# Second feed-forward half: tokens of a batch laid out four to a partition instead of one in 128

## What was changed

In the second half (`nth` is 1) partition p holds the tokens 4p to 4p + 3 of a batch. The load of x, the store and reload of the residual, the loads of the expert rows and the store of the output then move 4 KB for each partition in one piece. The buffer of the expert rows has its two choices ahead of the four tokens. A second table of token numbers is made at the start, with one more iota on GpSimd and one more copy on VectorE. The first half and the linear attention are untouched.

```diff
+        rows = "(p t) d -> p t d" if nth else "(t p) d -> p t d"
+        token = w["token"][nth]
...
-                sp.dma_start(X[:, :, :], x_in[a - START].rearrange("(t p) d -> p t d", p=P)).then_inc(x_loaded, 16)
+                sp.dma_start(X[:, :, :], x_in[a - START].rearrange(rows, p=P)).then_inc(x_loaded, 16)
...
-                    sp.dma_start(xr_out[f - START].rearrange("(t p) d -> p t d", p=P), XR[:, :, :]).then_inc(xr_stored, 16)
+                    sp.dma_start(xr_out[f - START].rearrange(rows, p=P), XR[:, :, :]).then_inc(xr_stored, 16)
...
-                dve.tensor_scalar(AO[par][:, :, LAT + 1], w["token"][:, :], float((a - START) * S), None, ALU.add)
+                dve.tensor_scalar(AO[par][:, :, LAT + 1], token[:, :], float((a - START) * S), None, ALU.add)
...
-        R = [ctx.enter_context(nc.sbuf_tensor(f"{tag}_rows{b}", [P, T, 2, D], F32)) for b in range(B)]
+        R = [ctx.enter_context(nc.sbuf_tensor(f"{tag}_rows{b}", [P, 2, T, D], F32)) for b in range(B)]
...
-                    sp.dma_start(R[b][:, :, n, :], ys[at:at + S, :].rearrange("(t p) d -> p t d", p=P)).then_inc(rows_loaded[b], 16)
+                    sp.dma_start(R[b][:, n, :, :], ys[at:at + S, :].rearrange("(p t) d -> p t d", p=P)).then_inc(rows_loaded[b], 16)
...
-                act.dma_start(x_out[b].rearrange("(t p) d -> p t d", p=P), XR[b][:, :, :]).then_inc(y_stored, 16)
+                act.dma_start(x_out[b].rearrange("(p t) d -> p t d", p=P), XR[b][:, :, :]).then_inc(y_stored, 16)
...
-                        last = dve.scalar_tensor_tensor(XR[b][:, t, :], R[b][:, t, n, :], CW[:, b * T + t, n:n + 1],
+                        last = dve.scalar_tensor_tensor(XR[b][:, t, :], R[b][:, n, t, :], CW[:, b * T + t, n:n + 1],
...
+                    pool.iota(counts[:, OTHER:OTHER + S // P], pattern=[[1, S // P]], base=0,
+                              channel_multiplier=S // P).then_inc(diag, 1)
...
-                        sp.dma_start(XR[b][:, :, :], xr[b].rearrange("(t p) d -> p t d", p=P)).then_inc(xr_loaded, 16)
+                        sp.dma_start(XR[b][:, :, :], xr[b].rearrange("(p t) d -> p t d", p=P)).then_inc(xr_loaded, 16)
```

More of the change, by code:

```diff
@@ L1741, in macaron @@
             "region": sb("region", [P, E]), "partition": sb("partition", [P, 1]),
-            "token": sb("token", [P, S // P]),
+            "token": [sb(f"token{n}", [P, S // P]) for n in range(2)],
             "rung": sb("rung", [P, B * S // P + 1]), "tile": sb("tile", [P, NT]),
@@ L1765, in load_and_make @@
                 RUNGS = TOKENS // P + 1
-                counts = inner.enter_context(nc.sbuf_tensor("counts", [P, 1 + E + RUNGS + NT + S // P + 2], I32))
+                OTHER = 1 + E + RUNGS + NT + S // P + 2
+                counts = inner.enter_context(nc.sbuf_tensor("counts", [P, 1 + E + RUNGS + NT + 2 * (S // P) + 2], I32))
                 block = inner.enter_context(nc.Block())
@@ L1815, in _ @@
                               channel_multiplier=1).then_inc(diag, 1)
-                    pool.iota(counts[:, 1 + E + RUNGS + NT + S // P:], pattern=[[P, 2]],
+                    pool.iota(counts[:, OTHER:OTHER + S // P], pattern=[[1, S // P]], base=0,
+                              channel_multiplier=S // P).then_inc(diag, 1)
+                    pool.iota(counts[:, 1 + E + RUNGS + NT + S // P:OTHER], pattern=[[P, 2]],
                               base=2 * TOKENS + E * P, channel_multiplier=1).then_inc(diag, 1)
@@ L1820, in _ @@
                 def _(dve):
-                    dve.wait_ge(diag, 9)
+                    dve.wait_ge(diag, 10)
                     dve.tensor_copy(w["ident_b"][:, :], ident[:, :]).then_inc(made, 1)
@@ L1826, in _ @@
                     dve.tensor_copy(w["tile"][:, :], counts[:, 1 + E + RUNGS:1 + E + RUNGS + NT]).then_inc(made, 1)
-                    dve.tensor_copy(w["token"][:, :],
+                    dve.tensor_copy(w["token"][1][:, :], counts[:, OTHER:OTHER + S // P]).then_inc(made, 1)
+                    dve.tensor_copy(w["token"][0][:, :],
                                     counts[:, 1 + E + RUNGS + NT:1 + E + RUNGS + NT + S // P]).then_inc(made, 1)
@@ L1830, in _ @@
                                       ALU.add).then_inc(made, 1)
-                    dve.tensor_copy(w["aside"][:, :], counts[:, 1 + E + RUNGS + NT + S // P:]).then_inc(made, 1)
+                    dve.tensor_copy(w["aside"][:, :], counts[:, 1 + E + RUNGS + NT + S // P:OTHER]).then_inc(made, 1)
                     dve.wait_ge(q_full_loaded, 16)
@@ L1838, in _ @@
                                       ALU.mult).then_inc(made, 1)
-                    dve.wait_ge(made, 8 + DC + 1)
+                    dve.wait_ge(made, 9 + DC + 1)
         dims = (B, S, D, H, HD, KPH, E, F)
```

## The computation

```python
def _forward(hs, ...):                      # hs: 8 x 512 x 256, layer-normed x
    Q = (hs @ q_w + q_b)...; K = (hs @ k_w + k_b)...; V = (hs @ v_w + v_b)...
    attn = softmax(Q[..., :8] @ K^T / sqrt(8))              # 16 heads
    ao = concat(attn @ V, zeros)
    mla_out = ao @ o_w + o_b
    probs = softmax(mla_out @ router_w + router_b)
    topw, topi = top_k(probs, 2); topw = topw / (topw.sum(-1) + 1e-08)
    h1 = gelu(mla_out @ w1[e] + b1[e]); h2 = h1 @ w2[e] + b2[e]
    return hs + 0.3 * sum_e combine[e] * h2[e]

x = x + 0.5 * _forward(_layernorm(x), ...)
x = x + _L0_attn_ref(_layernorm(x), Wq, Wk, Wv, betas, Wo)
x = x + 0.5 * _forward(_layernorm(x), ...)
```

## Where the time went without the edit

| what | value |
|---|---|
| time, median of 3 runs | 2160.52 us (2152.19 to 2161.12) |
| the profiled execution's own time | 2161.11 us |
| its span | 2159.4 us |
| granted TensorE clock, mean | 0.927 of full |
| busy: TensorE, VectorE, ScalarE, GpSimd | 1849.6, 1539.8, 926.3, 603.3 us |
| from DRAM read, to DRAM written | 86.75 MB, 58.34 MB |
| DMA packets | 146419, of which 134540 under 2 KB and 551 of 8 KB or more |
| first half's token loads and stores, linear attention | up to about 1315 us |
| second attention (`attend_and_route`) | from about 1315 us to about 1950 us |
| second pass over the experts | to about 2113 us |
| `combine` | first load issued at 2119.72 us, to the end |

### Its profile

The page is one execution under the profiler, slowest core; times in us unless marked ns, Lnnn a source line. Parts: engine busy times, 40 slices in busy tenths (PEclk is TensorE's granted clock), DMA queues, the critical chain, the costliest instruction groups (busy, mean ns, idle before and its releaser), DMA issues. The chain is left out here.

```text
span 2159.4 us, 38745 instructions
## 1 busy us (share of the span) xinstructions
PE 1849.6 (86%) x12392; PEld 1025.5 (47%) x12392; DVE 1539.8 (71%) x3941; ACT 926.3 (43%) x1694; POOL 603.3 (28%) x789
## 2 busy tenths in 40 slices
PE   1799999999949995999999983699999999769991
PEld 1443333333348883566666662133333332258880
DVE  2578888888456664788888763678898889346665
ACT  0136666666712222444444421056666666612220
POOL 2212333231236663000000001222233331246660
PEclk9789999999969997999999986589999999879995
DMA  8335333331022224111110005336333321023227
GB/s 200 62 48 124 75 75 65 64 62 29 22 68 71 71 71 146 40 41 40 41 41 11 11 11 114 68 65 137 65 67 65 73 53 23 29 90 120 81 70 243
DMA packets 146419, 154.12 MB, mean 71 GB/s; under 512 B 18828, under 2 KB 134540, under 8 KB 145868
## 3 DMA queue, kind: packets, MB, share of 16 engines
q1 hardware_dynamic: 118880, 104.35, 21.6%
q0 software_dynamic: 12928, 34.49, 4.8%
q10 hardware_dynamic: 14412, 12.79, 2.8%
HBM read 86.75 MB, written 58.34 MB: 67 GB/s over the span
## 5 line engine op out<-in xcount | busy, mean ns | idle before, releaser
L602 DVE TENSOR_REDUCE f_M<-bank 128x1 f32<-128x512 f32 x1024 | 672.7, 685 | 184.3 <-PE bank L885 174.2
L510 ACT ACTIVATE f_PT<-bank 128x512 f32<-128x512 f32 x1024 | 566.0, 607 | 264.8 <-PE bank L904 260.0
L885 PE MATMUL bank<-f_KS,f_QS 96*128 96x512 bf16 x1024 | 405.8, 403 | 59.0 <-DVE f_M L602 27.1
L904 PE MATMUL bank<-f_QS,f_KS 99*128 99x512 bf16 x1024 | 383.6, 387 | 27.5 <-ACT f_PT L510 16.8
L904 PEld LDWEIGHTS bank<-f_QS,f_KS 99*128 99x128 bf16 x1024 | 100.0, 100 | 390.6 <-ACT f_PT L510 276.7
L914 PE MATMUL bank<-f_PT,f_V 128*32 128x512 f32 x2048 | 273.8, 605 | 0.0
L885 PEld LDWEIGHTS bank<-f_KS,f_QS 96*128 96x128 bf16 x1024 | 101.9, 100 | 179.6 <-DVE f_M L602 109.5
L1146 PE MATMUL bank<-f_room,f1m_gT 128*128 x568 | 137.4, 386 | 0.1
L1146 PE MATMUL bank<-f_room,f2m_gT 128*128 x568 | 136.2, 383 | 0.3
L439 POOL DMA_INDIRECT routed_rows<-f_AO,f_rows_i x128 | 123.6, 965 | 42.1 <-issue 42.1
L1084 ACT ACTIVATE f2m_gT<-f2m_hb 128x512 f32<-128x512 f32 x71 | 44.7, 630 | 161.1 <-DVE f2m_hb L1108 158.8
(11 more groups left out here) (256 smaller groups left out, 3058.2 us busy)
## 6 DMA issues: line engine op xcount, KB each, us to landing
f_QS<-q_parts SPq DMA_DIRECT2D x192, 64.0 KB
f_KS<-k_parts SPq DMA_DIRECT2D x168, 64.0 KB
xr<-f_xr SPq DMA_DIRECT2D x16, 512.0 KB, 3.2
f_room<-in_L_ffn_w SPq DMA_DIRECT2D x2, 4096.0 KB, 22.6
fc_rows<-expert_rows SPq DMA_DIRECT2D x16, 512.0 KB, 10.9
la_rows<-expert_rows POOLq DMA_DIRECT2D x14, 512.0 KB, 5.1
q_parts<-f_q SPq DMA_DIRECT2D x16, 384.0 KB, 2.5
k_parts<-f_k SPq DMA_DIRECT2D x16, 384.0 KB, 2.5
```

The costliest lines, as they stand in the source:

```text
L510: act.activation(PT[:, i % 8, :], score_bank(e, i)[:, :], ACT.Exp).then_inc(probs_ready, 1)
L602: dve.tensor_reduce(M[:, t, h:h + 1], SCM[(a * SC + i) % 3][:, :], AX.X, ALU.max).then_inc(scm_drained, 1)
L885: pe.matmul(SCM[(a * SC + i) % 3][:, :], QS[par][0:K_MAX, h, t * P:(t + 1) * P], KS[par][0:K_MAX, h, :], start=True, stop=True).then_inc(s ...
L904: pe.matmul(score_bank(a, i)[:, :], KS[par][0:K_EXP, h, t * P:(t + 1) * P], QS[par][0:K_EXP, h, :], start=True, stop=True).then_inc(sce_fi ...
```

## Forecast, written ahead of the run

The prediction took the DMA engines to bound the kernel where the change reaches the end. Savings of 2.5 us there and 0.3 us on x loads, less 0.3 us, gave about 2.5 us: 2158 us, range 2149 to 2165 us.

## On the chip

New time over old: 0.9958, so close to no change.

The changed kernel took 2149.68 us (median of 20 runs, 2137.84 to 2154.68), the kernel before 2157.11 us in 20 runs beside it. The ratio is 0.9958 with a 95% interval of 0.9945 to 0.9970: faster by 0.42%, 6.5 to 11.9 us by the interval and 7.4 us by the medians. The profiled execution took 2151.65 us and spans 2149.9 us.

A forecast was written before the change was run, and what follows sets the result against it.

The forecast's parts named there:

- the sum: Whole kernel: 2.5 us plus 0.3 us less 0.3 us, about 2.5 us or 0.1% faster.
- DMA bound at the end: Last stage: 24 transfers, 12.6 MB, 32.9 us at 383 GB/s; larger packets save 0 to 5 us, likeliest 2.5 us.
- The way to a loss that the prediction feared most: 4 KB pieces in one partition fill queues less evenly; steady rate falls by 15%, time becomes 2166 us.
- The bound from the larger packets of the other queue: Another kind of queue: 2.7 KB packets also move 21 bytes per ns, no faster; called a weak bound.
- x loads and residual: Second half: only the first x load is waited for, some 0.3 us could go; residual lies under other work.
- the expected 0.3 us: Second half's first x load: of 1.4 us for 0.5 MB at 383 GB/s, some 0.3 us could go.
- Elsewhere little lies on the path: Outside the end: x loads are issued about 46 us apart, a batch ahead; some 0.3 us could go.
- One iota and one copy at the start: Start of the kernel: the added iota and copy cost at most about 0.5 us.

The follow-up runs named there:

- the full change in its second set: The changed kernel unaltered, run once more on the same chip as three follow-up kernels: 2148.24 us, ratio 0.9958 to the kernel before.

## Looking back

### Why the prediction was right about combine and wrong about the sum

**Measured.** The change made the kernel 0.42% faster (ratio 0.9958, 0.9945 to 0.9970; medians 2157.11 and 2149.68 us). The forecast was 2158 us from 2160.52 us, so 2.5 us or 0.1%: the right side, with about a third of the size.

**The main cause** has two parts. By the profiles 2.9 us come from the last stage, whose rows move in 4 KB pieces. Another 4.4 us come from the first 65 us of the launch, where nothing was meant to change: the second token table moved every later buffer by 32 bytes, and the buffers of the stacked queries and keys (QS and KS) came to start on a multiple of 256 bytes. Their filling at the start of the launch then took 71 ns a packet instead of 80 ns, and the copies of the first queries and keys into them began at 46.8 us instead of 49.8 us. The first score product, which waits for that DMA traffic, came at 60.7 us instead of 65.2 us. With the table alone added it came at 60.8 us; with the full change but the two tables packed, so that no buffer moved, at 64.7 us; in the kernel before with its later buffers moved by 64 bytes instead of 32, so that QS and KS start 32 bytes past a multiple of 256, at 64.3 us. The filling's packet took 70 to 72 ns in the four profiles with the move of 32 bytes and 78 to 81 ns in the four without it. That the move does it is shown; that it acts through QS and KS is argued, since every later buffer moves with them. The filling's source, a buffer of zeros, was 128, 160 and 192 bytes past a multiple with no move, the move of 32 and the move of 64.

**DMA bound at the end: right.** The last stage (the combining of the experts' results, bound by the DMA engines) was expected to gain 0 to 5 us, likeliest 2.5 us, as 12.6 MB at the DMA engines' rate. It fell from 39.7 to 36.8 us; with its loads and stores alone changed it took 37.4 us, and with them alone put back 39.7 us. The mean rate over 20 us went from 375 to 403 GB/s, and a main-queue packet from 46.6 ns for 1 KB to 151 ns for 3.65 KB (0.703 of 16 engines times 20 us, over 1490 packets of 5.44 MB). That is 21 bytes per ns before and 24 after, or 13% more, which overstates the gain: the packet times of the two queues overlap, and their shares add to 109% before and 102% after. The way to a loss that the prediction feared most, a steady rate 15% lower, did not come: the level rate rose from 385 to 418 GB/s.

The Trainium skill, DMA: Bandwidth & Descriptors, section "Why small descriptors are slow (HBM only)", gives each packet an overhead of about three cycles over one cycle per 32 bytes. Worked out as an estimate, 35 cycles for 32 and 131 for 128 make 4 KB pieces 7% quicker. The measured rates differ by 7.5% over the 20 us and by 8.6% where they are level, so the trace agrees in size. It does not isolate the cause, since the kernel with its expert rows on a multiple of 256 bytes took 1.2 us off this stage with pieces of 1 KB.

**The bound from the larger packets of the other queue: of no use.** That they move 21 bytes per ns too said nothing about this queue, as the prediction itself feared.

**x loads and residual: about right.** Little was expected of them, since they lie a batch ahead. An x load landed after 4.2 us instead of 4.7 us, but from the first x load of the second half to the first residual store it took 21.7 us after and 21.1 us before, so the expected 0.3 us did not show. Whether more came of them further on stays open. From that x load to the first load of the last stage the four kernels with 4 KB pieces for x and residual took 802.2 to 802.4 us, three of those with 1 KB pieces 803.9 to 804.4 us, but the fourth (the table alone) 799.7 us. The changed kernel with the last stage put back was 4.7 us faster than the kernel before (1.1 to 8.2 us), the table alone 2.2 us (5.6 us faster to 1.1 us slower); the difference of 2.5 us between them is within their intervals.

**The step that failed: "Elsewhere little lies on the path ... One iota and one copy at the start cost at most about 0.5 us."** It priced what the second table of token numbers executes and not where it lies. The instructions cost 0.14 us (the first x load is issued at 9.54 us instead of 9.40 us). The address was the term that was missing, and worth 4.4 us at the start.

The same skill page, section "How a descriptor splits into AXI transactions", says that a descriptor that does not start on a multiple of 256 bytes pays for the bytes below its start and is cut in more transactions. By that rule a 1 KB piece 224 or 32 bytes past a multiple is, as an estimate, five transactions instead of four. The page tells of bytes that are fetched, while QS, KS and the expert rows are written here. The runs agree in direction for both classes of buffers; they do not tell 256 from 64 or 128 for the filling, as only moves of 32 and 64 bytes were tried.

**What stays open** is how much of the 4.4 us reaches the total. The lead is there in each of the four profiles with the move of 32 bytes (first score product at 60.7 to 61.3 us) and in none of the three with the old places (64.7 to 65.7 us). The totals are blunter: the table alone is 2.2 us faster, with an interval over zero, and the full change with packed tables is 7.1 us faster (4.3 to 9.9 us), against 9.1 us (5.0 to 13.1 us) for the full change in its second set. The difference of 2 us is within both intervals. Much of the spread goes with the granted clock of TensorE: over the 144 timed executions of these kernels the total falls by 1.57 us for each 0.001 of mean granted clock (a line fitted with one constant for each kernel and chip). At equal clock the full change is 5.7 us under before, packed 3.1 us, the table alone 3.4 us, the last stage alone 2.1 us, all but the last stage 3.9 us, and the kernel before with a move of 64 bytes 2.4 us, each to about 0.8 us. These add up, 3.4 and 2.1 us to 5.5 us. But they understate savings made at a low clock, since cutting such time raises the mean by itself: the last stage runs at 0.50 of full clock, and 2.9 us less of it raises the mean by 0.0006, worth 0.9 us by that line (an estimate). So the two causes together hold most of the gain; their shares of the total are known only roughly, 2 to 3 us for the last stage and 2 to 4.4 us for the address.

### What to carry to other kernels

Where a stage is bound by the DMA engines, compare bytes per ns of a packet in that queue and stage, and price larger pieces from there: 1 KB to 4 KB gave 7.5% in GB/s. Before a new buffer is added, however small, look at what it does to the start of every buffer behind it, and try the big DMA targets on multiples of 256 bytes. When a lead in the profile is older than the first changed instruction, don't call it luck: test a kernel that has the lead's possible cause and nothing else.

### What the runs showed of the hardware

- The cost of 1 KB pieces goes with where the buffers start within their partition. The filling of QS and KS took 80 ns a packet with them 224 bytes past a multiple of 256, 78 ns at 32 bytes past, and 71 ns on a multiple. The last stage in 1 KB pieces took 38.5 us with its row buffers on a multiple of 256, and 39.6 to 39.7 us with them 192 or 224 bytes past one.
- Pieces of 4 KB moved at a level 418 GB/s in the last stage, pieces of 1 KB at 385 GB/s, with loads and stores mixed.
- SyncE issued sixteen loads of 512 KB in 8.9 to 9.6 us as 4 KB pieces and in 22.5 to 23.8 us as 1 KB pieces, with the DMA engines over 90% busy either way: so the issues went with the number of packets. No run tells what their delay alone costs.
